# One VectorE sum in place of two for the two groups whose relu ScalarE computes

**Profile.** How to read it: one execution, slowest core, us unless ns; L and a number is a source line. 1 busy time by engine, 2 the same in 40 slices (tenths; PEclk the granted TensorE clock), 3 DMA queues, 4 the chain that set the end, 5 groups by cost and what they waited for, 6 DMA issues and landing times.

```text
span 2835.8 us, 98367 instructions
## 1 busy us (share of the span) xinstructions
PE 2634.9 (93%) x29483; PEld 2141.3 (76%) x29483; DVE 2664.4 (94%) x5192; ACT 2563.5 (90%) x6133; POOL 1980.7 (70%) x2248
## 2 busy tenths in 40 slices
PE   0999999999999999999999999999999995867877
PEld 0888888888888888888888888888888884634444
DVE  7999999999999999999999999999999997669998
ACT  0999999999999999999999999999999993459998
POOL 0788788788887888878878888788887883522222
PEclk9999999999999999999999999999999996679999
DMA  6000000000000000000000000000000000000000
GB/s 143 10 10 10 10 10 10 10 10 10 10 9 10 10 10 10 10 10 10 10 10 10 10 10 9 10 10 10 10 10 10 10 9 1 0 1 7 7 7 8
DMA packets 150717, 34.59 MB, mean 12 GB/s; under 512 B 148299, under 2 KB 148811, under 8 KB 150567
## 3 DMA queue, kind: packets, MB, share of 16 engines
q1 hardware_dynamic: 149399, 33.69, 6.2%
q10 hardware_dynamic: 1296, 0.63, 0.1%
HBM read 9.87 MB, written 2.10 MB: 4 GB/s over the span
## 4 chain that ended last, share of the span: by engine, by line
PE 82%; issue 9%; POOL 4%; DVE 2%; SPq 1%; DMA 1%; ACT 1%; POOLq 0%; DVEq 0%; ACTq 0%
PE bank L1177 40%; PE bank L1193 28%; PE bank L1165 11%; POOL xs L572 2%; PE bank L1159 1%; DMA xcur<-xs 1%; PE bank L1252 1%; PE bank L1287 1%; PE bank L1259 0%; POOL xs L579 0%; SPq L420 0%; POOL xs L581 0%; POOL xs L514 0%; POOL xs L533 0%; SPq L446 0%
## 5 line engine op out<-in xcount | busy, mean ns | idle before, releaser
L478 POOL TENSOR_TENSOR ptlo<-pt,pthi 128x375 f16<-128x375 f32 x1640 | 1459.9, 902 | 473.4 <-ACT pthi L611 473.2
L1177 PE MATMUL bank<-ablk,h0hi 125*128 125x150 f16 (+1 forms) x9840 | 1294.1, 239 | 0.9 <-DVE h0lo L873 0.9
L1177 PE MATMUL bank<-ablk,h0lo 125*128 125x150 f16 (+1 forms) x4920 | 1129.3, 239 | 0.0
L873 DVE SCALAR_TENSOR_TENSOR h0lo<-bank,h0hi 125x384 f16<-125x384 f32 x1640 | 905.9, 552 | 69.4 <-ACT h0hi L606 12.8
L611 ACT ACTIVATE pt<-bank 128x375 f32<-128x375 f32 x1640 | 803.0, 490 | 76.1 <-PE bank L1177 3.4
L606 ACT ACTIVATE h0hi<-bank 125x384 f16<-125x384 f32 x1640 | 829.0, 506 | 16.4 <-PE bank L1165 16.4
L1177 PEld LDWEIGHTS bank<-ablk,h0hi 125*128 125x128 f16 x9840 | 838.8, 97 | 4.4 <-DVE h0lo L873 1.2
L611 ACT ACTIVATE pthi<-bank 128x375 f16<-128x375 f32 x1640 | 800.0, 488 | 0.0
L885 DVE SCALAR_TENSOR_TENSOR q<-bank,col,abar 128x375 f32<-128x375 f32 x1230 | 738.9, 601 | 1.1 <-PE bank L1193 0.9
L1165 PEld LDWEIGHTS bank<-w0b,yt 72*128 72x128 f16 x4920 | 400.4, 100 | 230.5 <-DMA yt<-ylo 66.8
L896 DVE TENSOR_REDUCE hbar<-q 128x750 f32 (+1 forms) x615 | 568.4, 924 | 0.2
(11 more groups left out here) (226 smaller groups left out, 2198.8 us busy)
## 6 DMA issues: line engine op xcount, KB each, us to landing
yt<-yhi SPq DMA_DIRECT2D x816, 8.8 KB
yt<-ylo SPq DMA_DIRECT2D x816, 8.8 KB
xs<-in_x SPq DMA_DIRECT2D x20, 360.4 KB, 19.1
xcur<-xs SPq DMA_DIRECT2D x205, 35.2 KB, 2.2
out<-xs SPq DMA_DIRECT2D x16, 128.0 KB, 2.0
ew<-in_ew SPq DMA_DIRECT2D x3, 512.0 KB
bn1row<-in_bn1t ACTq DMA_DIRECT2D x1, 320.0 KB, 4.6
bn2row<-in_bn2t ACTq DMA_DIRECT2D x1, 160.0 KB, 6.6
```

What stands on the lines that cost most here:

```text
L478: pool.tensor_tensor(ptlo[:, s % PBUF, :], pt[:, s % PBUF, :], pthi[:, s % PBUF, :], ALU.subtract)\
L873: v.scalar_tensor_tensor(h0lo[:, s % HBUF, :], bank[s % 2][0:BLOCK, 0:BLOCKS * C], 0.0, h0hi[:, s % HBUF, :], ALU.max, ALU.subtract).then_ ...
L1177: mm = pe.matmul(bank[2 + s % 2][:, c0:c0 + width], h[:, s % HBUF, b * C:(b + 1) * C], a[0:BLOCK, ABASE[b]:ABASE[b] + width], start=first, ...
```

**Old kernel.**

| what | value |
|---|---|
| time of the profiled execution | 2837.59 us |
| span of it in the profile | 2835.8 us |
| TensorE matmuls busy | 2634.9 us (93%) |
| VectorE busy | 2664.4 us (94%) |
| ScalarE busy | 2563.5 us (90%) |
| GpSimd busy | 1980.7 us (70%) |
| mean granted TensorE clock | 0.974 |
| TensorE's share of the chain that ended last | 82% |

**Task.**

```python
def _layer(x, A, W, b, g, be, m, v, relu):
    x = jnp.einsum('btvc,co->btvo', x, W)
    x = jnp.einsum('uv,btvo->btuo', A, x)
    x = x + b
    x = (x - m) * (g * jax.lax.rsqrt(v + EPS)) + be
    if relu:
        x = jax.nn.relu(x)
    return x
x = _layer(x, A, W0, b0, g0, be0, m0, v0, relu=True)
x = _layer(x, A, W1, b1, g1, be1, m1, v1, relu=True)
x = _layer(x, A, W2, b2, g2, be2, m2, v2, relu=False)
return x.mean(axis=2)
```

**Patch.**

```diff
-SUMS = {1: [(-1, [6, 7])], 2: [(-1, [3])], 4: [(0, [1, 2])], 5: [(0, [0])], 7: [(0, [4, 5])]}
+SUMS = {0: [(-1, AWAY)], 1: [(-1, [6, 7])], 4: [(0, [1, 2])], 7: [(0, [4, 5])]}
...
                 if not (isinstance(i, int) and i == 0):
-                    pool.wait_ge(away_free, (i - 1) * len(AWAY) + k + 1)
+                    pool.wait_ge(away_free, i * len(AWAY))
...
             def sum_h1(i, groups):
                 n = len(groups)
-                frames = hbar[:, bass.ds(i * STEP + groups[0] * FRAMES, n * FRAMES)]
-                for mine, src, made, done in ((AWAY, qaway, away_q, away_free), (NEAR, q, q_done, q_free)):
-                    if groups[0] in mine:
-                        k = mine.index(groups[0])
-                        v.wait_ge(made, i * len(mine) + k + n)
-                        v.tensor_reduce(frames, src[:, k:k + n, :].rearrange("p g (f u) -> p (g f) u", u=V), X, ALU.add)\
-                         .then_inc(done, n)
+                if groups is AWAY:
+                    v.wait_ge(away_q, i * n + n)
+                    span = hbar[:, bass.ds(i * STEP, (AWAY[1] + 1) * FRAMES)].rearrange("p (g f) -> p g f", f=FRAMES)
+                    v.tensor_reduce(span[:, AWAY[0]:AWAY[1] + 1:AWAY[1] - AWAY[0], :],
+                                    qaway[:, :, :].rearrange("p g (f u) -> p g f u", u=V), X, ALU.add).then_inc(away_free, n)
+                else:
+                    k = NEAR.index(groups[0])
+                    v.wait_ge(q_done, i * len(NEAR) + k + n)
+                    v.tensor_reduce(hbar[:, bass.ds(i * STEP + groups[0] * FRAMES, n * FRAMES)],
+                                    q[:, k:k + n, :].rearrange("p g (f u) -> p (g f) u", u=V), X, ALU.add)\
+                     .then_inc(q_free, n)
```

**Effect.** Change in run time: +5.5%.

The changed kernel takes 2992.11 us (median of 4 runs, 2990.91 to 2992.84), the kernel before 2834.36 us beside it: the ratio is 1.0553, with a 95% interval of 1.0535 to 1.0571. That is 157.8 us more.

What follows compares the result with a forecast made beforehand. TensorE bounds the tower (82% of the chain), waiting once per pass in a loop through VectorE's ylo. 203 passes of 0.84 us add 171 us, giving 3006 us; less about 10 us, 2996 us, range 2960 to 3016.

Steps and rivals of the forecast that it cites:

- The loop with hardly any slack: From ylo on VectorE through four transfers to TensorE's step 5: 4.69 us without slack, so a delay repeats every pass.
- What is removed earns nothing: Two VectorE operations of 534 ns leave steps 5 and 2, where VectorE next waits for ScalarE; step 0 starts no earlier.
- The later relu of group 7 and the later h0lo cost nothing of their own: Both come later around VectorE's new sum, h0lo in step 1; they cost at most what the ylo stall already covers.
- The size of the step: The new VectorE sum ahead of ylo delays ylo, transfers and TensorE's step 5 by 0.84 us per pass, 171 us in all.
- What comes back: Small waits behind GpSimd in step 5 that a later TensorE no longer meets: about 10 us taken off.
- The other side: VectorE, freed in step 5, gets ahead by the new sum's time; time stays 2835 us. Chance within 0.2%: 0.03.

**Why the prediction was right.**

**The main cause.** The time is 157.8 us longer (2992.11 us against 2834.36) because the merged sum stands in VectorE's order ahead of ylo, the low half of the next features. It holds VectorE 0.84 us; ylo, the four transfers that carry it and its high half, and the load of TensorE's step 5 that needs them come later by that, and the next ylo follows TensorE. With the sum and ylo exchanged and all else of the change in place, the kernel took 2837.25 us against 2836.29 of the kernel before.

**The loop with hardly any slack: right.** The prediction read three facts from the trace of before: the sync engine waited once per pass for ylo, issued the first transfer 0.12 us after it, and TensorE's load waited for the last transfer. The stretch from ylo's end to that load was 4.69 us before and after. That TensorE's weight load waited 37 times in 36 passes, 0.33 us each, told that ylo came late in every pass. Such a count alone doesn't prove a limit: with ylo put first, the weight loads waited 51 times in the same 400 us for a late h0lo, up to 0.2 us, and the time stayed. What proves it is that the matmuls of step 5 lost time behind the load, 0.29 us in the chain of before where such a step takes 0.17, and that a delay of ylo came through to the time.

**What is removed earns nothing: right.** The prediction said that taking the two sums out of steps 5 and 2 can't make VectorE earlier at step 0, since it waits there for ScalarE. The changed kernel with ylo put first has both sums out of those steps too, and isn't faster (2837.25 us against 2836.29); VectorE waits once per pass for ScalarE in it, up to 0.2 us, behind the place that the sum of step 5 left.

**The later relu of group 7 and the later h0lo cost nothing of their own: right.** With ylo put first both are still late by 0.84 us, and the time is that of the kernel before.

**The size of the step: right.** It took 0.84 us from a like sum of `q`; the merged sum, with its strided output, held VectorE 0.84 us.

**What comes back: right in kind, a little small.** The prediction took off about 10 us for small waits behind GpSimd in step 5 that a later TensorE no longer meets. 203 x 0.84 are 170.5 us, 157.8 were measured, so about 13 us came back; the pass lengths, 11.87 against 11.11, give 0.08 us per pass, 16 us. The kernel before had two limits side by side in step 5: the transfers at the load of W0, which cost 0.12 us in the chain, and the multiplication with W1 (`w1_product`), which cost 0.08 us more. With ylo moved ahead of h0lo in the kernel before, the wait for the transfer was gone, the one at W1 grew to 0.19 us, and the time stayed at 2838.09 us. That it is GpSimd's low part that W1 waits for is read from the traces, where W1's load follows the start of that operation by 1.03 us in both kernels; no kernel with a faster GpSimd was run. A delay of ylo of d makes the pass the larger of 11.11 and 11.03 + d:

| ahead of ylo, against before | d, us | pass by this rule | pass measured | time, us |
|---|---|---|---|---|
| h0lo moved behind it | -0.46 | 11.11 | 11.11 | 2838.09 |
| nothing (merged sum behind it) | 0 | 11.11 | 11.11 | 2837.25 |
| one sum of 375 | 0.45 | 11.48 | 11.49 | 2912.52 |
| merged sum of 750 | 0.84 | 11.87 | 11.87 | 2992.11 |
| two sums of 375 | 0.90 | 11.93 | 11.93 | 3005.46 |

(The first d is an estimate, from the 0.46 us that h0lo holds VectorE. The measured pass is the distance of the first and the last ylo, over 203. The constant 11.03 is 11.87 less 0.84, from the changed kernel, and agrees with 11.11 less the 0.08 us at W1; the rows of one sum and of two test it.)

**The sentence that went too far.** The prediction said of the 4.69 us from ylo to the load that nothing in them has slack. That is right of this stretch, but the pass as a whole had 0.08 us between the two limits. The prediction's own deduction allowed for it without naming it as slack.

**The other side.** The way to an unchanged time that the prediction named would have needed VectorE to get ahead by a whole sum while TensorE stalls. VectorE does catch up then, and idles behind ScalarE, about 0.5 us in step 5 and 0.2 us in step 6 (25.5 us in 34 passes), but that is a wait for work that hangs on TensorE; all that leads to ylo starts again from TensorE's stalled step.

**What to carry to other kernels.**

In a pipeline over several engines, look for the wait that occurs once in every pass on the engine that holds the chain, even if it is only 0.3 us of 11 and that engine shows 100% busy; then see in the chain whether the step behind it takes longer than its like (0.29 us against 0.17 here). If it does, whatever is put ahead of its source, on an engine that isn't the limit by its busy share, can be paid in every pass. Such a wait tells what a delay would cost and not what its removal would give: with it gone the time stayed, as the next limit stood 0.08 us behind it. Saving instructions on an engine that waits for others earned nothing here, and the order in which it takes them can cost a lot: put first what starts a transfer, and behind it what nobody waits for.

**What the runs showed of the hardware.**

- A VectorE sum of 375 fp32 elements per partition lasts 534 ns in the records but holds the engine 0.45 us before the next begins; one of 750 lasts 924 ns and holds it 0.84 us. The difference is 0.39 us for 375 elements, and so about 0.06 us per operation is what merging two saves: 0.90 us became 0.84. The Trainium skill, "Perfetto Trace Analysis", section "Optimizing Scalar/DVE Operations", names about 60 ns of overhead per VectorE operation on SBUF and says that grouping can help if the engine is saturated. The runs agree with the first. As for the second, here the place in the loop decided and not the busy share: in 1000 to 1400 us VectorE was busy 97% of the time in the kernel before, and the merge earned nothing with ylo first; with two sums ahead of ylo it was busy 91%, and merging these was worth 13 us (3005.46 against 2992.11).
- Each of the four transfers into `yt`, of 8.8 KB, takes the sync engine about 0.8 us to issue, one after the other, and TensorE is released 2.1 us after the last issue has begun; that makes up the 4.7 us from ylo's end to the load. In the chain of waits of the changed kernel:

```profile
1200.32 0.77 SPq L409
1201.13 0.77 SPq L409
1201.94 2.10 DMA yt<-ylo
1204.09 0.35 PE bank L1169 x3
```

  The fourth issue begins at 1201.94, inside the stretch of 2.10 us. The Trainium skill, "Perfetto Trace Analysis", section "What "DMA-bound" means", says that the record on an issuing engine's track is the making of descriptors and not the movement of data; this trace agrees, since TensorE's matmul starts 1.4 us after the last issue record has ended (1201.13 + 1.57 = 1202.70 in the timeline, against 1204.09).
- TensorE's granted clock didn't fall through its stalls: it was 1.00 in 1000 to 1400 us, before and after (its higher level, 2.4 GHz), with matmuls busy 400.00 us of 400 before, by ends that the profile models, and 373.44 us after. So the loss is the wait alone, and no slower matmul.
